# Attention and FFN over 32 batches: the next batch's normalised x is turned and moved between the second norm's blocks and the probabilities' blocks, and gets a block buffer of its own

## The chip, the cores and the metric

One core of a Trainium2 chip runs the whole program in one launch. The metric is the time of that launch on the device in microseconds, lower is better. The kernel before takes 1920.61 us (median of 3 runs, 1919.59 to 1921.64).

## The reference, cut to what matters

```
def layernorm(x): m, v = mean(x), var(x); return (x - m) / sqrt(v + 1e-5)
# x, ctx: [32, 512, 512] f32; Wq, Wk, Wv, W: [512, 512]
q = layernorm(x) @ Wq.T + bq;  k = ctx @ Wk.T + bk;  v = ctx @ Wv.T + bv
x = x + softmax(q @ k.T) @ v                  # per batch, no scale
Wl = up_aux @ (lora_up @ (lora_down @ down_aux))
x = x + layernorm(x) @ W.T + b + layernorm(x) @ Wl.T
```

## The kernel before, in words

The weights are folded once at the start: M = Wq^T Wk, and W + Wl. After that each of the 32 batches (512 rows, 4 tiles of 128) is five 512x512x512 products on TensorE: `g` (M with the normalised x, transposed), `scores` (g with the context), `v`, `output` (probabilities with v) and `ffn` (the second norm with W + Wl). Each operand is split into a high and a low fp32r part, and a tile's product is 12 matmuls (4 chunks of the contraction, times hi*hi, lo*hi, hi*lo). So a batch is 5 x 4 x 12 = 240 matmuls of 128x512.

A step `b` issues on TensorE (PE): g(0..3) and v(0) of batch b, scores(0..3), v(1..3), then ffn(0..3) of batch b-1, then output(0..3) of batch b. g and v share two banks (`bank_gv`), output and ffn two others (`bank_af`). So v(0) waits until VectorE has taken `gT_lo` of g(2) out of its bank, and output(0) until VectorE has added ffn(2) to x (`y_of`, L667). g(0) waits chunk by chunk for `xnT_lo`.

ScalarE (ACT) writes the high parts (`hi_of_g`, `hi_of_v`, ...), the exponentials and the two norms' rows (`norm_of_x` L329 for batch b+1, `norm_of_x1` L374 for batch b or b-1). VectorE (DVE) writes the low parts that come out of banks, the row maxima, the norms' statistics, the residual sums (`x1` L716, `y` L667), the low part of the probabilities (`lo_of_p`), `dot_of_x` (L642: a row's product with a vector u, which corrects the softmax's maximum) and the block transposes (`turn`, L646). GpSimd (POOL) writes the low parts of ctx, xnT and x1T, which it reads from SBUF, adds the two bias rows to x, and makes the norms' `rstd` and `offset`. `offset` of the first norm (L517) needs the statistics of all four tiles.

Three operands have to be transposed per batch: the normalised x of the next batch (`xnT`), the probabilities (`pT`) and the second norm's rows (`x1T`). DVE transposes 32x32 blocks into a block buffer, and 16 DMAs per operand on the SyncE queue (`move_blocks`) put the blocks where they belong, in `xnT_lo`, `pT_lo`, `x1T_lo`. Then `hi_of_*` and `lo_of_*` split them. `x_blocks` serves both xnT and x1T, and `p_blocks` the probabilities. In a step the queue moves x1T, then pT, then xnT.

The order on every engine is the order in which the code is written, in `step`; engines meet by semaphores alone, and a wait holds everything behind it on that engine. Batches 1 to 30 run in a loop of ten passes, three batches to a pass.

Of the kernel before, what the change touches and what calls it, by code (L numbers as in the profile page):

```python
# [17 lines left out]
def xattn_ffn_kernel(nc, x, ctxT, wq, wk, wkT, wvT, wT, bq, bk_column, bk, bv, b_ffn,  # L18
# [11 lines left out]
    with ExitStack() as stack:  # L30
# [29 lines left out]
        p_blocks = sb("p_blocks", [P, NQ, NT, NT, Q])  # L60
        x_blocks = sb("x_blocks", [P, NQ, NT, NT, Q])
# [11 lines left out]
        wkT_raw = p_blocks[:, :, :, :, :].rearrange("p d c j r -> p d (c j r)")  # L73
        spare = x_blocks[:, :, :, :, :].rearrange("p d c j r -> p d (c j r)")
# [156 lines left out]
        def _(sp):  # L231
# [46 lines left out]
            def step(third, slot, first=False, last=False):  # L278
# [10 lines left out]
                if not first:  # L289
                    sp.wait_ge(x1_turned, count(b - 1, NT - 1))  # L290
                    move_blocks(x_blocks, x1T_lo, x1T_in)
                if not last:
                    sp.wait_ge(ctx_lo_set, count(b, NT - 1))
                    load_ctx(b + 1)
                if not first:
                    sp.wait_ge(p_turned, count(b - 1, NT - 1))
                    move_blocks(p_blocks, pT_lo, pT_in)
                if not last:
                    sp.wait_ge(g_done, count(b, NT - 1))
                    sp.wait_ge(xn_turned, count(b, NT - 1))  # L300
                    move_blocks(x_blocks, xnT_lo, xnT_in)
# [12 lines left out]
        def _(act):  # L314
# [3 lines left out]
            def norm_of_x(b, slot, j, first=False):  # L318
# [4 lines left out]
                else:  # L323
                    act.wait_ge(offset_set, b + 1)
                    act.wait_ge(dot_set, count(b, NT - 1))
# [51 lines left out]
            def step(third, slot, first=False, last=False):  # L377
# [50 lines left out]
                if first:  # L428
                    act.wait_ge(ctx_in, DMA)
                    for c in range(NT):  # L430
                        hi_of_ctx(b, c)
                hi_of_g(2)
                hi_of_g(3)
# [4 lines left out]
                elif not last:  # L438
                    norm_of_x(b + 1, next_slot, 0)
                    norm_of_x(b + 1, next_slot, 1)  # L440
# [13 lines left out]
                if not first and not last:  # L454
                    norm_of_x(b + 1, next_slot, 2)
# [5 lines left out]
                elif not last:  # L461
                    norm_of_x(b + 1, next_slot, 3)
                hi_of_v(2)
                if first:
                    first_hi_of_p(2)
                    norm_of_x(b + 1, next_slot, 2)
                hi_of_v(3)
# [10 lines left out]
                if not last:  # L478
# [19 lines left out]
        def _(pool):  # L498
# [76 lines left out]
            def step(third, slot, first=False, last=False):  # L575
                b = third * 3 + slot
                next_slot, past_slot = (slot + 1) % 3, (slot + 2) % 3
                if first:
# [4 lines left out]
                    pool.wait_ge(bias_in, 2 * DMA)  # L583
                else:
                    for j in range(NT):
                        add_b(b - 1, past_slot, j)
                if not last:
                    rstd_of_x(b + 1)
                    q_dot_bk_of(b + 1, next_slot)
                for j in range(NT):  # L590
                    add_bv(b, slot, j)
                if not first:
                    for c in range(NT):
                        lo_of_x1(b - 1, c)
                if not last:
                    for c in range(NT):
                        lo_of_ctx(b + 1, c)
                    lo_of_xn(b + 1, 0)
                rstd_of_x1(b, 0)
                if not last:  # L600
                    lo_of_xn(b + 1, 1)
                rstd_of_x1(b, 1)
                if not last:
                    lo_of_xn(b + 1, 2)
                    lo_of_xn(b + 1, 3)
                rstd_of_x1(b, 2)
                rstd_of_x1(b, 3)
# [6 lines left out]
        def _(dve):  # L614
# [22 lines left out]
            def dot_of_x(b, slot, j):  # L637
                if j:
                    dve.wait_ge(dot_set, count(b, j - 1))
                elif not (isinstance(b, int) and b == 0):  # L640
                    dve.wait_ge(dot_set, count(b - 1, NT - 1))
# [7 lines left out]
            def turn_p(b, j):  # L649
                dve.wait_ge(p_set, count(b, j))  # L650
                turn(p_blocks, j, row[:, j % 2, :], p_turned)

            def turn_xn(b, j):
                dve.wait_ge(xn_set, count(b, j))
                turn(x_blocks, j, row[:, 2 + j % 2, :], xn_turned)

            def turn_x1(b, j):
                dve.wait_ge(xn1_set, count(b, j))
                if j == 0:

                    dve.wait_ge(xnT_in, (b + 1) * MOVES)
                turn(x_blocks, j, row[:, j % 2, :], x1_turned)
# [65 lines left out]
            def step(third, slot, first=False, last=False):  # L728
# [31 lines left out]
                def stats_and_dot(j):  # L760
                    if not last:
                        stats_of_x(b + 1, next_slot, j)
                        dot_of_x(b + 1, next_slot, j)

                def turn_next(j):
                    if not last:
                        if j == 0 and not first:

                            dve.wait_ge(x1T_in, b * MOVES)
# [322 lines left out]
```

## Time and profile before

| | before |
|---|---|
| median of the runs | 1920.61 us |
| the profiled execution, its own time | 1916.23 us |
| its span (first to last instruction) | 1914.3 us |
| PE busy | 1822.0 us (95%) |
| DVE / ACT / POOL busy | 1184.7 / 745.4 / 978.9 us |
| DMA, mean busy share | about 0.45 on the one queue, 205.53 MB in all |
| mean granted TensorE clock | 0.986 |

Busy time of PE is the union of its matmuls' spans, so it also holds time in which matmuls run slowly. Idle time of another engine costs nothing unless PE waits for it. The columns of the trace's views are told where its rows stand.

### The profile page before, as it was taken

How to read it: one execution, taken by the hardware profiler on the slowest of the kernel's cores; microseconds unless marked ns; L12 is line 12 of the kernel's file. 1: busy time of each engine (PE TensorE's matmuls, PEld its weight loads, DVE VectorE, ACT ScalarE, POOL GpSimd, SP SyncE). 2: the span in 40 equal slices, each digit the busy share in tenths (PEclk: the TensorE clock that was granted, in tenths of full speed). 3: DMA queues.
4: the chain of work that ended last, by engine and by line, in shares of the span. 5: the costliest groups of instructions: out<-in, count | busy, mean ns of one | idle time of the engine just before them, and what ended most of it. 6: DMA issues, size and time to landing. Idle time of an engine off the chain costs nothing.

```text
span 1914.3 us, 26081 instructions
## 1 busy us (share of the span) xinstructions
PE 1822.0 (95%) x7820; PEld 1468.7 (77%) x7820; DVE 1184.7 (62%) x2713; ACT 745.4 (39%) x1313; POOL 978.9 (51%) x1094
## 2 busy tenths in 40 slices
PE   7899999999999999999999999999999999999998
PEld 5677778777788777788777787777787777787787
DVE  5666555666656666556666655665656666556654
ACT  5344343443343433343433443433434433434431
POOL 3365454555454555454654554654545554545551
PEclk8989999999999999999999999999999999999999
DMA  5234544444444445444445454445444445444432
GB/s 182 64 90 114 123 99 108 100 113 117 107 113 110 94 113 123 101 119 89 113 108 130 98 122 82 113 114 110 112 107 101 110 118 110 110 110 99 113 74 66
DMA packets 843235, 205.53 MB, mean 107 GB/s; under 512 B 790794, under 2 KB 790794, under 8 KB 843168
## 3 DMA queue, kind: packets, MB, share of 16 engines
q1 hardware_dynamic: 843168, 204.90, 45.5%
q14 instruction: 57, 0.47, 0.1%
q8 instruction: 10, 0.16, 0.0%
HBM read 73.71 MB, written 33.55 MB: 56 GB/s over the span
## 4 chain that ended last, share of the span: by engine, by line
PE 42%; issue 26%; DVE 15%; POOL 12%; ACT 3%; SPq 1%; DMA 0%; DVEq 0%; POOLq 0%; ACTq 0%
PE bank_af L876 5%; PE bank_af L878 5%; PE bank_af L877 5%; PE bank_gv L876 5%; PE bank_gv L877 5%; PE bank_gv L878 5%; POOL ctx_lo L533 4%; PE bank_s L878 4%; PE bank_s L876 4%; PE bank_s L877 4%; POOL x1T_lo L543 3%; DVE stats L719 2%; DVE x_sb L716 2%; DVE stats L628 2%; DVE gT_lo L734 2%
## 5 line engine op out<-in xcount | busy, mean ns | idle before, releaser
L538 POOL TENSOR_TENSOR xnT_lo<-xnT_lo,xnT_hi 128x512 fp32r<-128x512 f32 x124 | 158.5, 1289 | 367.1 <-ACT xnT_hi L416 367.1
L876 PE MATMUL bank_gv<-xnT_hi,m_hi 128*128 128x512 f32 x512 | 216.1, 422 | 69.7 <-DVE gT_lo L734 41.3
L533 POOL TENSOR_TENSOR ctx_lo<-ctx_raw,ctx_hi 128x512 fp32r<-128x512 f32 x128 | 163.0, 1308 | 231.7 <-ACT ctx_hi L316 231.7
L646 DVE STREAM_TRANSPOSE x_blocks<-row 128x512 f32<-128x512 f32 x248 | 172.8, 697 | 129.2 <-ACT row L374 100.8
L620 DVE TENSOR_TENSOR v_lo<-bank_gv,v_hi 128x512 fp32r<-128x512 f32 x128 | 88.4, 691 | 218.5 <-ACT v_hi L388 218.5
L876 PE MATMUL bank_af<-v_hi,pT_hi 128*128 128x512 f32 x512 | 200.9, 392 | 8.0 <-DVE v_lo L620 5.4
L877 PE MATMUL bank_gv<-xnT_lo,m_hi 128*128 128x512 f32 x512 | 205.7, 402 | 0.0
L878 PE MATMUL bank_gv<-xnT_hi,m_lo 128*128 128x512 f32 x512 | 205.3, 401 | 0.0
L876 PE MATMUL bank_af<-wf_hi,x1T_hi 128*128 128x512 f32 x512 | 200.0, 391 | 1.9 <-DVE x1T_lo L620 1.9
L877 PE MATMUL bank_af<-v_lo,pT_hi 128*128 128x512 f32 x512 | 200.0, 391 | 0.0
L878 PE MATMUL bank_af<-v_hi,pT_lo 128*128 128x512 f32 x512 | 200.0, 391 | 0.0
L878 PE MATMUL bank_af<-wf_hi,x1T_lo 128*128 128x512 f32 x512 | 199.7, 390 | 0.0
L877 PE MATMUL bank_af<-wf_lo,x1T_hi 128*128 128x512 f32 x512 | 199.7, 390 | 0.0
L876 PE MATMUL bank_gv<-wv_hi,ctx_hi 128*128 128x512 f32 x512 | 199.6, 390 | 0.0
L876 PE MATMUL bank_s<-ctx_hi,gT_hi 128*128 128x512 f32 x512 | 199.3, 389 | 0.0
L878 PE MATMUL bank_gv<-wv_hi,ctx_lo 128*128 128x512 f32 x512 | 199.2, 389 | 0.0
L877 PE MATMUL bank_gv<-wv_lo,ctx_hi 128*128 128x512 f32 x512 | 199.2, 389 | 0.0
L878 PE MATMUL bank_s<-ctx_hi,gT_lo 128*128 128x512 f32 x512 | 199.2, 389 | 0.0
L877 PE MATMUL bank_s<-ctx_lo,gT_hi 128*128 128x512 f32 x512 | 199.2, 389 | 0.0
L876 PEld LDWEIGHTS bank_gv<-xnT_hi,m_hi 128*128 128x128 f32 x512 | 99.2, 194 | 129.3 <-DVE gT_lo L734 54.8
L416 ACT ACTIVATE xnT_hi<-xnT_lo 128x512 fp32r<-128x512 f32 x124 | 68.1, 620 | 268.8 <-DMA xnT_lo<-x_blocks 268.8
L563 POOL TENSOR_TENSOR x_sb<-x_sb,b_rows 128x512 f32<-128x512 f32 x128 | 169.8, 1359 | 2.3 <-issue 2.3
(118 smaller groups left out, 3653.9 us busy)
## 6 DMA issues: line engine op xcount, KB each, us to landing
x_sb<-in_x SPq DMA_DIRECT2D x128, 256.0 KB, 3.2
ctx_raw<-in_ctxT SPq DMA_DIRECT2D x32, 1024.0 KB, 5.4
out<-x_sb SPq DMA_DIRECT2D x128, 256.0 KB, 2.2
xnT_lo<-x_blocks SPq DMA_DIRECT2D x496, 64.0 KB, 2.1
x1T_lo<-x_blocks SPq DMA_DIRECT2D x496, 64.0 KB, 2.1
pT_lo<-p_blocks SPq DMA_DIRECT2D x496, 64.0 KB, 2.1
x_sb<-in_wq SPq DMA_DIRECT2D x4, 256.0 KB, 5.1
x_sb<-in_wk SPq DMA_DIRECT2D x4, 256.0 KB, 5.5
```

The lines of the kernel that those rows point to most:

```text
L416: act.activation(xnT_hi[:, c, :], full(xnT_lo[:, c, :]), ACT.Identity).then_inc(xnT_hi_set, 1)
L533: pool.tensor_tensor(ctx_lo[:, c, :], ctx_raw[:, c, :], full(ctx_hi[:, c, :]), ALU.subtract).then_inc(ctx_lo_set, 1)
L538: pool.tensor_tensor(xnT_lo[:, c, :], full(xnT_lo[:, c, :]), full(xnT_hi[:, c, :]), ALU.subtract).then_inc(xnT_lo_set, 1)
L543: pool.tensor_tensor(x1T_lo[:, c, :], full(x1T_lo[:, c, :]), full(x1T_hi[:, c, :]), ALU.subtract).then_inc(x1T_lo_set, 1)
L563: pool.tensor_tensor(x_sb[:, slot, j, :], x_sb[:, slot, j, :], b_rows[:, :], ALU.add).then_inc(x1b_set, 1)
L620: dve.tensor_tensor(lo, whole, full(hi), ALU.subtract).then_inc(done, 1)
L628: dve.bn_stats(stats[:, j, :], x_sb[:, slot, j, :]).then_inc(stats_set, 1)
L646: dve.transpose(blocks[:, :, :, j, :], source.rearrange("p (c d r) -> p d c r", d=NQ, r=Q)).then_inc(done, 1)
L716: dve.scalar_tensor_tensor(x_sb[:, slot, j, :], bank_af[j % 2][:, :], inv_sum[:, j:j + 1], x_sb[:, slot, j, :], ALU.mult, ALU.add).then_in ...
L876: pe.matmul(bank_[:, :], l_hi, r_hi, start=(c == 0), stop=False)
L877: pe.matmul(bank_[:, :], l_hi, r_lo, start=False, stop=False)
L878: last = pe.matmul(bank_[:, :], l_lo, r_hi, start=False, stop=(c == NT - 1))
```

## The change

The block buffers are renamed and used otherwise: `rows_blocks` serves x1T and pT in turn, `xn_blocks` the normalised x alone. SyncE's queue moves x1T, then xnT, then pT, and the load of the next context moves ahead of all three. The four turns of the next batch's x on DVE move from between the maxima and the v splits to behind lo_of_g(2), lo_of_g(3) and lo_of_v(0). For that the four `norm_of_x` of ACT move ahead of hi_of_g(2) (the first), ahead of hi_of_g(3) (two) and ahead of hi_of_v(0) (the last). DVE takes the statistics of x without the dots, two tiles at a time, and the four dots come after lo_of_v(1), (2) and (3). ACT splits xnT behind hi_of_v(2) and no longer at the end of the step. POOL splits xnT between x1T and ctx, makes `q_dot_bk` after it, and has the four `rstd` of the second norm in one piece at the end. Two waits guard the shared buffer, one the own buffer, and the dots wait for xn_turned. The loop body still holds three batches and the same matmuls.

The diff (context lines shortened):

```diff
@@ -57,8 +57,9 @@
-        p_blocks = sb("p_blocks", [P, NQ, NT, NT, Q])
-        x_blocks = sb("x_blocks", [P, NQ, NT, NT, Q])
+        rows_blocks = sb("rows_blocks", [P, NQ, NT, NT, Q])
+        xn_blocks = sb("xn_blocks", [P, NQ, NT, NT, Q])
@@ -286,19 +287,18 @@
                         load_x(b + 1, (slot + 1) % 3, j)
-                if not first:
-                    sp.wait_ge(x1_turned, count(b - 1, NT - 1))
-                    move_blocks(x_blocks, x1T_lo, x1T_in)
-                if not last:
                     sp.wait_ge(ctx_lo_set, count(b, NT - 1))
...
                 if not first:
-                    sp.wait_ge(p_turned, count(b - 1, NT - 1))
-                    move_blocks(p_blocks, pT_lo, pT_in)
+                    sp.wait_ge(x1_turned, count(b - 1, NT - 1))
+                    move_blocks(rows_blocks, x1T_lo, x1T_in)
                 if not last:
...
                     sp.wait_ge(xn_turned, count(b, NT - 1))
-                    move_blocks(x_blocks, xnT_lo, xnT_in)
+                    move_blocks(xn_blocks, xnT_lo, xnT_in)
+                if not first:
+                    sp.wait_ge(p_turned, count(b - 1, NT - 1))
+                    move_blocks(rows_blocks, pT_lo, pT_in)
                 if not first:
@@ -322,7 +322,7 @@
                     act.wait_ge(offset_set, b + 1)
-                    act.wait_ge(dot_set, count(b, NT - 1))
+                    act.wait_ge(dot_set, count(b - 1, NT - 1))
                     if j >= 2:
@@ -429,15 +429,19 @@
                         hi_of_ctx(b, c)
+                elif not last:
+                    norm_of_x(b + 1, next_slot, 0)
                 hi_of_g(2)
+                if not first and not last:
+                    norm_of_x(b + 1, next_slot, 1)
+                    norm_of_x(b + 1, next_slot, 2)
                 hi_of_g(3)
...
                 elif not last:
-                    norm_of_x(b + 1, next_slot, 0)
-                    norm_of_x(b + 1, next_slot, 1)
+                    norm_of_x(b + 1, next_slot, 3)
                 hi_of_v(0)
@@ -451,19 +455,18 @@
                 probabilities(3)
-                if not first and not last:
-                    norm_of_x(b + 1, next_slot, 2)
                 hi_of_v(1)
...
                     norm_of_x(b + 1, next_slot, 1)
-                elif not last:
-                    norm_of_x(b + 1, next_slot, 3)
                 hi_of_v(2)
...
                     norm_of_x(b + 1, next_slot, 2)
+                elif not last:
+                    for c in range(NT):
+                        hi_of_xn(c)
                 hi_of_v(3)
@@ -475,7 +478,7 @@
                         hi_of_p(c)
-                if not last:
+                if first:
                     for c in range(NT):
@@ -581,30 +584,30 @@
                     pool.wait_ge(bias_in, 2 * DMA)
+                    for j in range(NT):
+                        add_bv(b, slot, j)
+                    rstd_of_x(b + 1)
                 else:
...
                         add_b(b - 1, past_slot, j)
+                    if not last:
+                        rstd_of_x(b + 1)
+                    for j in range(NT):
+                        add_bv(b, slot, j)
+                    for c in range(NT):
+                        lo_of_x1(b - 1, c)
+                    if not last:
+                        for c in range(NT):
+                            lo_of_xn(b + 1, c)
                 if not last:
-                    rstd_of_x(b + 1)
                     q_dot_bk_of(b + 1, next_slot)
+                    for c in range(NT):
+                        lo_of_ctx(b + 1, c)
+                if first:
+                    for c in range(NT):
+                        lo_of_xn(b + 1, c)
                 for j in range(NT):
-                    add_bv(b, slot, j)
-                if not first:
-                    for c in range(NT):
-                        lo_of_x1(b - 1, c)
-                if not last:
-                    for c in range(NT):
-                        lo_of_ctx(b + 1, c)
-                    lo_of_xn(b + 1, 0)
-                rstd_of_x1(b, 0)
-                if not last:
-                    lo_of_xn(b + 1, 1)
-                rstd_of_x1(b, 1)
-                if not last:
-                    lo_of_xn(b + 1, 2)
-                    lo_of_xn(b + 1, 3)
-                rstd_of_x1(b, 2)
-                rstd_of_x1(b, 3)
+                    rstd_of_x1(b, j)
@@ -638,7 +641,8 @@
                 elif not (isinstance(b, int) and b == 0):
-                    dve.wait_ge(dot_set, count(b - 1, NT - 1))
+                    dve.wait_ge(xn_turned, count(b - 1, NT - 1))
                 dve.tensor_tensor_reduce(row[:, 2 + j % 2, :], x_sb[:, slot, j, :], u_rows[:, :], 1.0, 0.0,
@@ -648,18 +652,21 @@
                 dve.wait_ge(p_set, count(b, j))
-                turn(p_blocks, j, row[:, j % 2, :], p_turned)
+                if j == 0:
+                    dve.wait_ge(x1T_in, b * MOVES)
+                turn(rows_blocks, j, row[:, j % 2, :], p_turned)
...
                 dve.wait_ge(xn_set, count(b, j))
-                turn(x_blocks, j, row[:, 2 + j % 2, :], xn_turned)
+                turn(xn_blocks, j, row[:, 2 + j % 2, :], xn_turned)
...
                 dve.wait_ge(xn1_set, count(b, j))
-                if j == 0:
-                    dve.wait_ge(xnT_in, (b + 1) * MOVES)
-                turn(x_blocks, j, row[:, j % 2, :], x1_turned)
+                if j == 0 and not (isinstance(b, int) and b == 0):
+                    dve.wait_ge(pT_in, b * MOVES)
+                turn(rows_blocks, j, row[:, j % 2, :], x1_turned)
@@ -757,16 +764,22 @@
-                def stats_and_dot(j):
+                def stats_of_next(j):
                     if not last:
+                        if j == 0:
+                            dve.wait_ge(q_dot_set, b + 1)
                         stats_of_x(b + 1, next_slot, j)
+                def dot_of_next(j):
+                    if not last:
                         dot_of_x(b + 1, next_slot, j)
...
-                            dve.wait_ge(x1T_in, b * MOVES)
+                            dve.wait_ge(xnT_in, b * MOVES)
                         if j == 0 and first:
@@ -778,14 +791,16 @@
                     turn_x1(b - 1, 3)
-                    stats_and_dot(0)
+                    stats_of_next(0)
+                    stats_of_next(1)
                 else:
...
                 if not first:
-                    stats_and_dot(1)
+                    stats_of_next(2)
+                    stats_of_next(3)
                 else:
@@ -793,24 +808,25 @@
                 if not first:
-                    stats_and_dot(2)
+                    turn_next(0)
                 lo_of_g(3)
                 if not first:
-                    stats_and_dot(3)
+                    turn_next(1)
                 else:
...
                     split_of_wf()
+                else:
+                    turn_next(2)
+                    turn_next(3)
                 maximum(0)
...
                     turn_p(b, 0)
-                    turn_next(0)
                 maximum(2)
...
                     turn_p(b, 1)
-                    turn_next(1)
                 else:
@@ -821,21 +837,26 @@
                     for j in range(NT):
-                        stats_and_dot(j)
+                        stats_of_next(j)
                     turn_next(0)
...
                 else:
-                    turn_next(2)
+                    dot_of_next(0)
                 lo_of_v(2)
...
                 else:
-                    turn_next(3)
+                    dot_of_next(1)
+                    dot_of_next(2)
                 lo_of_v(3)
...
                     turn_next(3)
+                    for j in range(NT):
+                        dot_of_next(j)
+                else:
+                    dot_of_next(3)
                 for j in range(NT):
```

ACT in the loop, around the high parts of g. Before (`gT_hi` is hi_of_g, `row<-x_sb` at L374 norm_of_x1 and at L329 norm_of_x, `v_hi` hi_of_v):

```order
L382 REGISTER_ALU
L383 ACTIVATE gT_hi<-bank_gv,g_bias 128x512
L382 REGISTER_ALU
L383 ACTIVATE gT_hi<-bank_gv,g_bias 128x512 x2
L324 REGISTER_ALU
L325 ISA
L329 ACTIVATE row<-x_sb,offset,rstd 128x512 x2
L388 ACTIVATE v_hi<-bank_gv 128x512
```

The same place of ACT after:

```order
L383 ACTIVATE gT_hi<-bank_gv,g_bias 128x512
L324 REGISTER_ALU
L325 REGISTER_ALU
L329 ACTIVATE row<-x_sb,offset,rstd 128x512
L382 REGISTER_ALU
L383 ACTIVATE gT_hi<-bank_gv,g_bias 128x512
L329 ACTIVATE row<-x_sb,offset,rstd 128x512 x2
L383 ACTIVATE gT_hi<-bank_gv,g_bias 128x512
L329 ACTIVATE row<-x_sb,offset,rstd 128x512
L388 ACTIVATE v_hi<-bank_gv 128x512
```

Before, hi_of_g(1), (2) and (3) follow each other and two norms come behind them. After, one norm stands ahead of hi_of_g(2), two ahead of hi_of_g(3), one behind it.

POOL in the loop, from the last splits of ctx on. Before (`xnT_lo` the splits of xnT, the 128x1 `rstd` and `offset` the second norm's):

```order
L533 TENSOR_TENSOR ctx_lo<-ctx_raw,ctx_hi 128x512 x2
L538 TENSOR_TENSOR xnT_lo<-xnT_lo,xnT_hi 128x512
L548 TENSOR_TENSOR rstd<-var_eps,minus_half 128x1
L552 TENSOR_TENSOR offset<-minus_mean,rstd 128x1
L538 TENSOR_TENSOR xnT_lo<-xnT_lo,xnT_hi 128x512
```

After, from the last splits of xnT on (line numbers of the changed file):

```order
L541 TENSOR_TENSOR xnT_lo<-xnT_lo,xnT_hi 128x512 x2
L524 TENSOR_TENSOR q_mean<-minus_mean,sum_u 128x4
L527 TENSOR_TENSOR q_centred<-q_mean,dot_u 128x4
L529 TENSOR_TENSOR q_scaled<-q_centred,rstd 128x4
L531 TENSOR_TENSOR q_dot_bk<-q_scaled,bqbk 128x4
L536 TENSOR_TENSOR ctx_lo<-ctx_raw,ctx_hi 128x512 x4
L551 TENSOR_TENSOR rstd<-var_eps,minus_half 128x1
L555 TENSOR_TENSOR offset<-minus_mean,rstd 128x1
```

The splits of xnT and the four small q operations moved ahead of the splits of ctx, and the second norm's rstd no longer alternates with the splits of xnT.

## Rows read from the trace of the kernel before

**Rows 1.** What PE waited for in all: line, releaser, us in total, times, longest.

```profile
PE bank_gv L876 <- DVE gT_lo L734: 41.3, 29, 2.4
PE bank_gv L876 <- POOL xnT_lo L538: 26.6, 63, 5.1
```

**Rows 2.** PE's timeline: start us, us, engine line op, operands, [idle before <-releaser].

```profile
159.24 0.39 PE L876 MATMUL bank_gv<-xnT_hi,m_hi 128*128 128x512 f32 x1
...
1837.74 0.39 PE L876 MATMUL bank_gv<-xnT_hi,m_hi 128*128 128x512 f32 x1
```

**Rows 3.** PE's timeline, one batch (g from 913.55, v(0) at 927.05).

```profile
913.55 0.39 PE L876 MATMUL bank_gv<-xnT_hi,m_hi 128*128 128x512 f32 x1
...
915.47 0.50 PE L876 MATMUL bank_gv<-xnT_hi,m_hi 128*128 128x512 f32 x1 [0.41 <-POOL xnT_lo L538]
...
924.20 0.50 PE L876 MATMUL bank_gv<-xnT_hi,m_hi 128*128 128x512 f32 x1 [1.07 <-DVE gT_lo L734]
...
927.05 0.39 PE L876 MATMUL bank_gv<-wv_hi,ctx_hi 128*128 128x512 f32 x1
...
940.65 0.39 PE L876 MATMUL bank_gv<-wv_hi,ctx_hi 128*128 128x512 f32 x1
```

**Rows 4.** PE's timeline, the end of that batch: output(0), and the next g(0).

```profile
959.70 0.39 PE L876 MATMUL bank_af<-v_hi,pT_hi 128*128 128x512 f32 x1
...
970.59 0.39 PE L876 MATMUL bank_gv<-xnT_hi,m_hi 128*128 128x512 f32 x1
```

**Rows 5.** PE's timeline after longer waits, in batches 4 and 1.

```profile
284.26 0.73 PE L876 MATMUL bank_gv<-xnT_hi,m_hi 128*128 128x512 f32 x1 [2.18 <-DVE gT_lo L734]
284.78 0.63 PE L877 MATMUL bank_gv<-xnT_lo,m_hi 128*128 128x512 f32 x1
...
99.08 0.79 PE L876 MATMUL bank_gv<-xnT_hi,m_hi 128*128 128x512 f32 x1 [5.10 <-POOL xnT_lo L538]
```

**Rows 6.** DVE's timeline, the same batch: x1 of tile 3, then the g stage.

```profile
916.32 0.71 DVE L716 SCALAR_TENSOR_TENSOR x_sb<-bank_af,inv_sum,x_sb 128x512 f32<-128x512 f32 x1
...
920.77 0.65 DVE L628 BATCH_NORM_STATS2 stats<-x_sb 128x6 f32<-128x512 f32 x1
...
921.94 1.53 DVE L642 CUSTOM_DVE_ANT_0 row<-x_sb,u_rows 128x512 f32<-128x512 f32 x1
...
923.41 0.74 DVE L734 SCALAR_TENSOR_TENSOR gT_lo<-bank_gv,g_bias,gT_hi 128x512 fp32r<-128x512 f32 x1
...
928.96 0.68 DVE L628 BATCH_NORM_STATS2 stats<-x_sb 128x6 f32<-128x512 f32 x1
```

**Rows 7.** ACT's timeline, the same batch: hi_of_g(1), norm_of_x(0) and (1), hi_of_p.

```profile
920.45 0.69 ACT L383 ACTIVATE gT_hi<-bank_gv,g_bias 128x512 fp32r<-128x512 f32 x1 [0.35 <-PE bank_gv L878]
...
932.11 1.52 ACT L329 ACTIVATE row<-x_sb,offset,rstd 128x512 f32<-128x512 f32 x2 [4.17 <-POOL offset L517]
...
955.65 2.20 ACT L403 ACTIVATE pT_hi<-pT_lo 128x512 fp32r<-128x512 f32 x4 [3.96 <-DMA pT_lo<-p_blocks]
```

**Rows 8.** DVE's timeline, a batch that begins a pass of the loop.

```profile
1152.17 0.71 DVE L646 STREAM_TRANSPOSE x_blocks<-row 128x512 f32<-128x512 f32 x1 [2.91 <-issue]
```

**Rows 9.** The SyncE queue's timeline: the moves of pT and xnT.

```profile
943.44 10.70 SPq L250 DMA_DIRECT2D pT_lo<-p_blocks  x16
954.24 10.68 SPq L250 DMA_DIRECT2D xnT_lo<-x_blocks  x16
```

**Rows 10.** DVE's timeline at the end of the ffn: lo_of_p, y(2).

```profile
956.32 2.50 DVE L620 TENSOR_TENSOR pT_lo<-pT_lo,pT_hi 128x512 fp32r<-128x512 f32 x4 [1.17 <-ACT pT_hi L403]
958.73 0.68 DVE L667 TENSOR_TENSOR x_sb<-bank_af,x_sb 128x512 f32<-128x512 f32 x1
```

**Rows 11.** POOL's timeline, the same batch: splits of ctx.

```profile
950.21 5.05 POOL L533 TENSOR_TENSOR ctx_lo<-ctx_raw,ctx_hi 128x512 fp32r<-128x512 f32 x4 [7.09 <-ACT ctx_hi L316]
```

**Rows 12.** DVE and POOL side by side near the start.

```profile
14.33 1.77 DVE L620 TENSOR_TENSOR v_lo<-x_sb,v_hi 128x512 fp32r<-128x512 f32 x1
...
12.15 3.40 POOL L508 TENSOR_TENSOR v_lo<-x_sb,v_hi 128x512 fp32r<-128x512 f32 x2
```

More of the change, by code:

```diff
@@ L72, in xattn_ffn_kernel @@
         bq_rows, bk_rows = b_rows[:, :], bv_rows[:, :]
-        wkT_raw = p_blocks[:, :, :, :, :].rearrange("p d c j r -> p d (c j r)")
-        spare = x_blocks[:, :, :, :, :].rearrange("p d c j r -> p d (c j r)")
+        wkT_raw = rows_blocks[:, :, :, :, :].rearrange("p d c j r -> p d (c j r)")
+        spare = xn_blocks[:, :, :, :, :].rearrange("p d c j r -> p d (c j r)")
         up_sb, t1_sb, t2_sb = spare[0:UDIM, 0, :], spare[0:RANK, 1, :], spare[0:UDIM, 2, :]
@@ L586, in step @@
                         add_b(b - 1, past_slot, j)
-                if not last:
-                    rstd_of_x(b + 1)
-                    q_dot_bk_of(b + 1, next_slot)
-                for j in range(NT):
-                    add_bv(b, slot, j)
-                if not first:
+                    if not last:
+                        rstd_of_x(b + 1)
+                    for j in range(NT):
+                        add_bv(b, slot, j)
                     for c in range(NT):
                         lo_of_x1(b - 1, c)
+                    if not last:
+                        for c in range(NT):
+                            lo_of_xn(b + 1, c)
                 if not last:
+                    q_dot_bk_of(b + 1, next_slot)
                     for c in range(NT):
                         lo_of_ctx(b + 1, c)
-                    lo_of_xn(b + 1, 0)
-                rstd_of_x1(b, 0)
-                if not last:
-                    lo_of_xn(b + 1, 1)
-                rstd_of_x1(b, 1)
-                if not last:
-                    lo_of_xn(b + 1, 2)
-                    lo_of_xn(b + 1, 3)
-                rstd_of_x1(b, 2)
-                rstd_of_x1(b, 3)
+                if first:
[3 more added lines that the diff above has]
+                    rstd_of_x1(b, j)
             every_batch(pool, step)
@@ L838, in step @@
                     turn_next(3)
+                    for j in range(NT):
+                        dot_of_next(j)
+                else:
+                    dot_of_next(3)
                 for j in range(NT):
```

## The prediction

> **What bounds the kernel now.** I read the page's busy shares first (PE is busy for 95% of the span, no other engine above 62%), then the list of what PE waited for, then PE's timeline over one batch, and from each wait the timelines of DVE, ACT, POOL and the queue beside it. The kernel is PE plus PE's waits. Two waits make nearly all of them [rows 1]: for `gT_lo` from DVE, and for `xnT_lo` from POOL.
>
> One batch shows where. Matmuls follow each other every 0.227 us (v(0) at 927.05 to v(1) at 940.65 is 60 matmuls in 13.60 us [rows 3]). 240 of them are 54.4 us. From g(0) to v(0) stand 48 matmuls, 10.89 us, but that stretch (I call it the head) takes 13.50 us: 2.6 are lost at chunks 2 and 3 of g(0), for `xnT_lo`, and at g(3), for `gT_lo` of g(1) [rows 3]. From v(0) to the next g(0) (the tail) it is 970.59 - 927.05 = 43.54 us, which is 192 matmuls with nothing lost [rows 3, 4]. Over batches 2 to 30, 29 of them, the mean is (1837.74 - 159.24) / 29 = 57.88 us [rows 2]. It is above 57.05 because every third batch begins a pass of the loop: DVE then starts 2.9 us late [rows 8], the wait for `gT_lo` grows to about 2.2 us, and mostly the clock falls behind it.
>
> That fall is a price of its own. After waits of about 1.1 us matmuls stay at 0.39 us (0.50 for the first), the 2.4 GHz level. After the 2.18 us of batch 4 they take 0.63, the 1.2 GHz level, with a pitch of 0.43 instead of 0.23, and after 5.10 us the same [rows 3, 5]. Eight matmuls run so in batch 4, so 8 x 0.20 = 1.6 us.
>
> **What the change takes away.** The moves of xnT no longer come last. Before, they are issued from 954.24 to 964.9 and landed in time for 966.4 or so, and POOL still had to split them as g(0) began [rows 9]. After, they stand between x1T and pT, so g(0) finds `xnT_lo` ready: about 1.0 us a batch. POOL's rstd of the second norm no longer stands behind a split of xnT, so DVE's x1 of tile 3 starts at the end of output(3), not 2.8 us after g(0) began [rows 6]. From there to stats(0) of the next x are 920.77 - 916.32 = 4.45 us [rows 6], so stats(0) starts some 4.9 us after g(0), not 7.2. With the first dot (1.53 us beside POOL, [rows 6]) gone from in front of it, but stats(1) (1.17 us) there, lo_of_g(1) starts at about 7.3 and ends at 8.05, and g(3) would start at 8.17. So the wait at g(3) goes, 1.2 us with its restart. Together this is the 2.6 us of the head, plus the clock's falls. That is everything that there is to win.
>
> **What it adds: a norm in front of hi_of_g(2).** v(0) writes the bank of g(2), so it waits for lo_of_g(2), and that for hi_of_g(2). On ACT norm_of_x(0) now stands ahead of it. It waits for `offset`, which needs the statistics of all four tiles of the next x, and two of these stand on DVE behind lo_of_g(1). Times from g(0):
>
> - lo_of_g(1) starts at 7.3; its pitch to the next instruction is 0.66, so stats(2) starts at 7.98 and stats(3) 1.17 later, at 9.15. (0.66 and 1.17 are start to start in DVE's timeline, 923.41 and 920.77 to the next [rows 6].)
> - From the start of stats(3) to the start of norm_of_x(0), through POOL's rstd and offset, it was 932.11 - 928.96 = 3.15 us [rows 6, 7]. POOL's additions to x (from about 3.0, 5.5 us) are through by then. So norm_of_x(0) starts at 12.30.
> - Half of 1.52 us per norm [rows 7], then hi_of_g(2) at 13.0, 0.69 us [rows 7], then lo_of_g(2), 0.74 us [rows 6]: done at 14.50, and v(0) starts at 14.55.
>
> PE would have started it at 10.89. The wait costs 3.66 us, with 0.11 us of restart (0.34 to the next matmul, not 0.23). Its bounds: if DVE took lo_of_g(1) the moment hi_of_g(1) ended, all this would be 1.0 us earlier, 2.7 us; if stats(0) came as late as before, 2 us later, 5.7 us. I take 3.8. Before, the norms stood behind all four hi_of_g, and their wait of 4.17 us [rows 7] held only hi_of_v(0), which had slack.
>
> At a pass's start DVE is 2.9 us late [rows 8], of which 2.05 reach v(0) (the rest lay in DVE's waits); over 9 of 29 batches 0.6 us. The head is then 10.89 + 3.77 + 0.64 = 15.3 us.
>
> **The clock in the tail.** PE sits idle for 3.5 us before v(0), between the 2.18 us after which it fell and the 5.10 us after which it fell [rows 5]. I take a fall in nearly every batch, 1.7 us: 1.6 as in batch 4, with some longer. Bounds: nothing (should the 1.1 us waits be the nearer pattern), and 3 us, since after 5.10 us it stayed low for longer. The Trainium skill's "TensorE: Matmul & The Clock Gate", Part 1, says that the throttled clock is the default and that activity releases it; by that rule every longer wait is paid twice, as rows 5 agree, where a sum by waits alone would give 1.7 less per batch.
>
> **The queue and the bank of output(0).** Output(0) waits for y(2) on DVE, which stands behind lo_of_p(0..3), behind the landing of pT. Before, y(2) ended at 959.41 and output(0) started at 959.70: 0.3 us of slack [rows 4, 10]. Now xnT is moved first. Its fourth turn stands behind lo_of_v(0), and norm_of_x(3) ahead of hi_of_v(0), so it is turned at 21.3 to 21.8, the 16 moves take 10.8 us [rows 9] and pT starts at 32.1 to 32.6. The scores of this batch end such that pT could start 2.8 us after v(1), as before [rows 3, 9]. With the clock's fall v(1) is at 29.9, and the queue costs nothing; without it v(1) is at 28.3 and pT is 1.1 us late, 0.9 of it paid. pT is in ACT's hands 12.2 us after its first move (955.65 - 943.44 [rows 7, 9]), lo_of_p starts at 45.5, and output(0) could start at 48.9.
>
> **A collision on SBUF.** lo_of_p takes 2.50 us for four [rows 10], with POOL idle: its splits of ctx ended at 955.26 [rows 11]. Now POOL splits xnT first (from 36.7, the arrival of hi_of_xn behind hi_of_v(2)), while DVE makes dots 1 to 3; then the four q operations (1.1 us) wait for dot 3 (done at about 42.4), and ctx is split from about 44 to 50. lo_of_p falls into it. Where both engines work on two SBUF operands, DVE's low part took 1.77 us and POOL's 1.70 each, instead of 0.6 and 1.26; the dot of 1.53 us fell beside POOL as well [rows 6, 12]. So three of the four lo_of_p take about 1.6 us, they end at 50.9, y(2) at 51.6, and output(0) waits 2.7 us, with 0.4 for a clock that falls behind part of these waits. Bounds: 0 (no slowdown), and 4.5 (all four slow and the clock down each time). The dots' own slowdown puts y(0) at 43.4, just ahead of ffn(2) at 43.5: nothing, at most 1 us. The skill's "SBUF — State Buffer", section "Who interferes with whom", says that a DVE instruction with two SBUF inputs contends with a GpSimd instruction that reads SBUF. Rows 12 agree; its exclusive lock, each waiting for the other's whole instruction, would give the same 2.7 us.
>
> Everything else moves beside PE's work: the loads of x and ctx start after the last store, at about 55, and are needed at 62 or later; the guard waits on the shared buffer were met long before.
>
> **The sum.** After, a batch takes 15.3 + 43.54 + 1.7 + 2.7 + 0.4 = 63.6 us, against 57.88: 5.8 us more, over batches 1 to 30 174 us. Batch 0 and 31 change by about 1 us each way. The profiled execution spans 1914.3 us (1916.23 by its own time, 4.4 us below the median); the difference is put on the median, which becomes 1920.6 + 174 = 2095 us.
>
> **Rivals.** (a) The wait at v(0) and the clock's fall come, but not the collision: lo_of_p and ctx's splits miss each other, or slow each other little. Then 15.3 + 43.54 + 1.7 = 60.5 us, 79 us more: 2000. For it: y(2) has slack without it when the clock falls. Against it: the overlap is over 3 us wide. (b) The same, and the clock stays up as well: 59.8 with 0.9 for the queue, 1978. Against it rows 5. (c) The waits feed each other: the clock stays low for longer after v(0) (3 us) and falls at output(0) each time (1.6): 66.4 us, 2175. (d) Not slower: lo_of_g(2) is ready less than 2.6 us after 10.89, because the statistics of the next x are early enough on DVE. That is the point from which it decides. It would need norm_of_x(0) at 11.1, so lo_of_g(1) at 6.1, when hi_of_g(1) itself ends at 6.3. Even there a batch is 57.1 plus 0.3, about 1907. (e) The move doesn't matter because x1T or the stores hold the queue: excluded, since x1T's moves end near 16, before xnT is turned.
>
> **How the numbers follow.** The forecast 0.52, (a) 0.20, (b) 0.08, (c) 0.14, (d) 0.06, half of it within 0.2% of 1920.6, which is what measurements of this kernel can tell. The forecast's own range is 2050 to 2130. The range of 8 in 10 takes in (a) and most of (c): 1990 to 2160. Faster 0.03, same 0.03, slower 0.94.
>
> **What would show it.** PE's waits: `xnT_lo` gone but for batch 1, and `gT_lo` as the releaser of the first matmul of v(0) (about 3.5 us, 30 times), not of g(3). ACT: norm_of_x(0) idle before, ended by POOL's offset, and hi_of_g(2) right behind. Clock below 0.98 on average. DVE: lo_of_p four in over 4.5 us and POOL's splits of ctx beside it, then PE's output(0) waiting for x_sb L667's successor for over 2 us. If v(0) starts within 13.5 us of g(0), the forecast is wrong at its root; if output(0) waits less than 1 us, (a) holds.

## The result, and the profile after

The changed kernel takes 2113.66 us (median of 4 runs, 2112.46 to 2115.84), against 1920.1 for the kernel before in the runs beside it: a ratio of 1.101, 95% interval 1.0991 to 1.1029. It is 10% slower. The forecast was 2095 us, in a range of 1990 to 2160.

PE does the same 7820 matmuls. What it waited for, in all (line, releaser, us, times, longest), in the changed kernel:

```profile
PE bank_gv L897 <- DVE gT_lo L741: 113.3, 49, 3.6
PE bank_af L897 <- DVE x_sb L674: 82.4, 31, 2.9
...
PE bank_gv L897 <- POOL xnT_lo L541: 4.5, 1, 4.5
```

Of [rows 1] the wait for `xnT_lo` has gone from 63 times to one. The wait for `gT_lo` went from 41.3 to 113.3 us, and a wait for `x_sb` (y(2), in front of output(0)) of 82.4 us is new: it is there in all batches from 1 on. PE's timeline over batch 15, whose g(0) starts at 1007.06:

```profile
1021.35 0.47 PE L897 MATMUL bank_gv<-wv_hi,ctx_hi 128*128 128x512 f32 x1 [3.15 <-DVE gT_lo L741]
...
1023.12 0.63 PE L897 MATMUL bank_gv<-wv_hi,ctx_hi 128*128 128x512 f32 x1
...
1058.57 0.50 PE L897 MATMUL bank_af<-v_hi,pT_hi 128*128 128x512 f32 x1 [2.71 <-DVE x_sb L674]
...
1060.55 0.63 PE L898 MATMUL bank_af<-v_lo,pT_hi 128*128 128x512 f32 x1
...
1071.18 0.39 PE L897 MATMUL bank_gv<-xnT_hi,m_hi 128*128 128x512 f32 x1
```

v(0) starts 14.29 us after g(0) (13.50 before, [rows 3]), output(0) 51.51 us after it, and the batch takes 64.12 us. Behind both waits matmuls take 0.63 us, the 1.2 GHz level, as in [rows 5]. The page's mean granted clock fell from 0.986 to 0.949.

Why v(0) is late is in ACT's and DVE's timelines of the same batch:

```profile
1012.70 0.69 ACT L383 ACTIVATE gT_hi<-bank_gv,g_bias 128x512 fp32r<-128x512 f32 x1 [1.33 <-PE bank_gv L899]
1019.03 0.81 ACT L329 ACTIVATE row<-x_sb,offset,rstd 128x512 f32<-128x512 f32 x1 [5.64 <-POOL offset L520]
1019.75 0.67 ACT L383 ACTIVATE gT_hi<-bank_gv,g_bias 128x512 fp32r<-128x512 f32 x1
...
1014.38 0.74 DVE L741 SCALAR_TENSOR_TENSOR gT_lo<-bank_gv,g_bias,gT_hi 128x512 fp32r<-128x512 f32 x1
...
1020.45 0.75 DVE L741 SCALAR_TENSOR_TENSOR gT_lo<-bank_gv,g_bias,gT_hi 128x512 fp32r<-128x512 f32 x1 [2.98 <-ACT gT_hi L383]
```

After hi_of_g(1) ACT sits idle for 5.64 us in front of norm_of_x(0), for POOL's offset. hi_of_g(2) stands right behind it, DVE idles 2.98 us for that, and v(0) starts 0.15 us after lo_of_g(2) ends. norm_of_x(0) starts 11.97 us after g(0); the prediction had 12.30.

Why output(0) is late, in the same batch (the queue, ACT, DVE, POOL):

```profile
1028.53 10.68 SPq L251 DMA_DIRECT2D xnT_lo<-xn_blocks  x16
1039.44 10.69 SPq L251 DMA_DIRECT2D pT_lo<-rows_blocks  x16
...
1051.64 2.20 ACT L403 ACTIVATE pT_hi<-pT_lo 128x512 fp32r<-128x512 f32 x4 [3.95 <-DMA pT_lo<-rows_blocks]
...
1052.31 5.60 DVE L623 TENSOR_TENSOR pT_lo<-pT_lo,pT_hi 128x512 fp32r<-128x512 f32 x4 [1.16 <-ACT pT_hi L403]
1057.83 1.28 DVE L674 TENSOR_TENSOR x_sb<-bank_af,x_sb 128x512 f32<-128x512 f32 x2
...
1043.49 6.41 POOL L541 TENSOR_TENSOR xnT_lo<-xnT_lo,xnT_hi 128x512 fp32r<-128x512 f32 x4 [4.40 <-ACT xnT_hi L416]
...
1050.84 5.92 POOL L536 TENSOR_TENSOR ctx_lo<-ctx_raw,ctx_hi 128x512 fp32r<-128x512 f32 x4
```

lo_of_p takes 5.60 us where it took 2.50 [rows 10]. POOL's splits of ctx, 5.05 us at 950.21 and done before lo_of_p began [rows 11], now run from 1050.84 to 1056.76, beside it, and take 5.92. An lo_of_v that lay wholly beside a split of xnT, and single instructions of the two engines in the collision:

```profile
1046.97 0.68 DVE L623 TENSOR_TENSOR v_lo<-bank_gv,v_hi 128x512 fp32r<-128x512 f32 x1
...
1053.34 1.75 POOL L536 TENSOR_TENSOR ctx_lo<-ctx_raw,ctx_hi 128x512 fp32r<-128x512 f32 x1
1053.86 1.78 DVE L623 TENSOR_TENSOR pT_lo<-pT_lo,pT_hi 128x512 fp32r<-128x512 f32 x1
1055.05 1.72 POOL L536 TENSOR_TENSOR ctx_lo<-ctx_raw,ctx_hi 128x512 fp32r<-128x512 f32 x1
1055.56 1.75 DVE L623 TENSOR_TENSOR pT_lo<-pT_lo,pT_hi 128x512 fp32r<-128x512 f32 x1
```

Those with both operands in SBUF alternate and both engines' take longer; the one that reads a bank and one SBUF operand keeps its 0.68 us. The queue isn't it in this batch: pT is moved at 1039.44, 0.03 us after its last turn.

Averaged over batches 2 to 30 of PE's timeline, against the prediction's terms:

| us per batch | before | predicted | after |
|---|---|---|---|
| g(0) to v(0) | 14.30 | 15.3 | 14.97 |
| v(0) to ffn(0), 21.76 of work: the clock | 21.76 | 23.5 | 23.33 |
| ffn(0) to output(0), 10.88 of work: the wait | 10.93 | 13.6 | 13.77 |
| output(0) to the next g(0), 10.88 of work: the clock | 10.89 | 11.3 | 12.41 |
| the batch | 57.88 | 63.6 | 64.47 |

Batch 1 stands apart. It took 60.2 us and takes 72.3. Here POOL splits all four of xnT before any rstd of the second norm, and xnT itself arrives late, as in the kernel before:

```profile
97.20 4.98 POOL L541 TENSOR_TENSOR xnT_lo<-xnT_lo,xnT_hi 128x512 fp32r<-128x512 f32 x4 [4.09 <-ACT xnT_hi L416]
102.13 0.55 POOL L551 TENSOR_TENSOR rstd<-var_eps,minus_half 128x1 f32<-128x1 f32 x1
...
103.83 0.71 DVE L650 STREAM_TRANSPOSE rows_blocks<-row 128x512 f32<-128x512 f32 x1 [12.62 <-ACT row L374]
...
110.48 0.50 PE L897 MATMUL bank_gv<-xnT_hi,m_hi 128*128 128x512 f32 x1 [3.58 <-DVE gT_lo L741]
```

DVE sat idle for 12.62 us in front of turn_x1(0), and PE waited 3.58 us in front of g(2), besides the wait at v(0).

### The profile page after: what moved, and what is told of

It reads as the page before. It is cut to its first block and busy times, and to the rows that moved or that the text cites. A ratio compares the mean times of both kernels' runs of the same rounds, so it can differ in the third digit from the quotient of the medians.

```text
span 2114.0 us, 26122 instructions
## 1 busy us (share of the span) xinstructions
PE 1895.1 (90%) x7820; PEld 1523.9 (72%) x7820; DVE 1340.3 (63%) x2713; ACT 744.6 (35%) x1313; POOL 1028.0 (49%) x1094
## 5 line engine op out<-in xcount | busy, mean ns | idle before, releaser
L546 POOL TENSOR_TENSOR x1T_lo<-x1T_lo,x1T_hi 128x512 fp32r<-128x512 f32 x124 | 157.7, 1295 | 309.2 <-ACT x1T_hi L412 309.2
L897 PE MATMUL bank_gv<-wv_hi,ctx_hi 128*128 128x512 f32 x512 | 218.4, 426 | 94.5 <-DVE gT_lo L741 94.5
L897 PE MATMUL bank_af<-v_hi,pT_hi 128*128 128x512 f32 x512 | 222.6, 435 | 85.8 <-DVE x_sb L674 82.4
L551 POOL TENSOR_TENSOR rstd<-var_eps,minus_half 128x1 f32<-128x1 f32 x128 | 70.2, 549 | 457.9 <-DVE var_eps L730 457.9
L374 ACT ACTIVATE row<-x_sb,offset,rstd 128x512 f32<-128x512 f32 x128 | 104.1, 814 | 495.7 <-POOL offset L555 495.7
L541 POOL TENSOR_TENSOR xnT_lo<-xnT_lo,xnT_hi 128x512 fp32r<-128x512 f32 x124 | 197.3, 1625 | 136.1 <-ACT xnT_hi L416 136.1
L899 PE MATMUL bank_gv<-wv_hi,ctx_lo 128*128 128x512 f32 x512 | 217.4, 425 | 0.0
L650 DVE STREAM_TRANSPOSE rows_blocks<-row 128x512 f32<-128x512 f32 x248 | 174.8, 705 | 46.7 <-ACT row L374 24.5
L898 PE MATMUL bank_s<-ctx_lo,gT_hi 128*128 128x512 f32 x512 | 199.7, 390 | 0.0
L897 PEld LDWEIGHTS bank_gv<-wv_hi,ctx_hi 128*128 128x128 f32 x512 | 105.6, 206 | 129.3 <-issue 107.1
L536 POOL TENSOR_TENSOR ctx_lo<-ctx_raw,ctx_hi 128x512 fp32r<-128x512 f32 x128 | 187.6, 1497 | 21.3 <-ACT ctx_hi L316 21.3
```

The costliest lines, as they stand in the source:

```text
L374: act.activation(row[:, j % 2, :], x_sb[:, slot, j, :], ACT.Identity, bias=offset1[:, j:j + 1], scale=rstd1[:, j:j + 1]).then_inc(xn1_set, 1)
L536: pool.tensor_tensor(ctx_lo[:, c, :], ctx_raw[:, c, :], full(ctx_hi[:, c, :]), ALU.subtract).then_inc(ctx_lo_set, 1)
L541: pool.tensor_tensor(xnT_lo[:, c, :], full(xnT_lo[:, c, :]), full(xnT_hi[:, c, :]), ALU.subtract).then_inc(xnT_lo_set, 1)
L546: pool.tensor_tensor(x1T_lo[:, c, :], full(x1T_lo[:, c, :]), full(x1T_hi[:, c, :]), ALU.subtract).then_inc(x1T_lo_set, 1)
L551: pool.tensor_tensor(rstd1[:, j:j + 1], var_eps1[:, j:j + 1], minus_half[:, :], ALU.pow).then_inc(rstd1_set, 1)
L650: dve.transpose(blocks[:, :, :, j, :], source.rearrange("p (c d r) -> p d c r", d=NQ, r=Q)).then_inc(done, 1)
```

## The experiments

All times stand beside the kernel before on the same chip: 1917.91 us for the first four runs, 1918.36 for the last four.

**1. The norms behind hi_of_g(3) again (ACT alone).**

```diff
-                elif not last:
-                    norm_of_x(b + 1, next_slot, 0)
                 hi_of_g(2)
-                if not first and not last:
-                    norm_of_x(b + 1, next_slot, 1)
-                    norm_of_x(b + 1, next_slot, 2)
                 hi_of_g(3)
...
                 elif not last:
-                    norm_of_x(b + 1, next_slot, 3)
+                    for j in range(NT):
+                        norm_of_x(b + 1, next_slot, j)
                 hi_of_v(0)
```

Expected:

> The changed kernel with one edit on ACT: the four norm_of_x stand behind hi_of_g(3) again. Theory A (the wait at v(0) is made by norm_of_x(0) ahead of hi_of_g(2)): v(0) starts 10.9 us after g(0) in two of three batches instead of 14.3, the clock doesn't fall there, and the wait before output(0) stays at about 3 us, since it has another cause; about 4.5 us less per batch, near 1975 us. Rival B (the statistics or POOL's additions to x hold the head, ACT's order only passes it on): v(0) stays at 13 us or later, over 2060 us.

Measured: 1965.59 us, ratio 1.0253 (1.0226 to 1.0280), 148 us less than the changed kernel. v(0) starts 11.2 us after g(0) in two of three batches, and matmuls behind it run at full clock. PE's waits in this run:

```profile
PE bank_af L893 <- DVE x_sb L670: 87.0, 31, 3.0
PE bank_gv L893 <- DVE gT_lo L737: 17.3, 19, 3.4
```

The wait for `gT_lo` fell from 113.3 to 17.3 us, and that for `x_sb` stayed. So the wait at v(0) is made by the norm ahead of hi_of_g(2), the only one of the four that stands ahead of what v(0) waits for, and not by the statistics or POOL's additions in themselves, but for the last 0.3 us (experiment 4). The clock fell behind output(0) in 15 of 29 batches instead of 25, 0.6 us per batch less; that is what the expectation did not have.

The 2.9 us before output(0) are not made up as in the changed kernel. The scores end earlier, so the moves of pT begin 1.2 us after its last turn, when those of xnT end, and two of lo_of_p are slowed and not three (in batch 8 they take 1.65, 1.77, 0.68 and 0.68 us).

**2. POOL splits only 64 of the 512 columns of ctx.** The kernel leaves out the low part of the other columns: from batch 2 on they keep batch 1's values (not batch 0's, as the expectation has it). The order stays.

```diff
-            def lo_of_ctx(b, c):
+            def lo_of_ctx(b, c, n=512):
...
-                        lo_of_ctx(b + 1, c)
+                        lo_of_ctx(b + 1, c, 512 if first else 64)
```

> The changed kernel, but POOL splits only 64 of the 512 columns of ctx from batch 1's on (the other columns of ctx_lo keep batch 0's values, so part of the computation is left out). Order, queue and waits are unchanged. Theory A (the wait before output(0) is lo_of_p slowed by POOL's splits of ctx): lo_of_p takes 2.5 us for four instead of 5.6, the wait before output(0) of 2.7 us goes and with it one fall of the clock; 2.7 + 1.5 = 4.2 us less per batch, near 1985 us. Rival B (pT lands late since xnT is moved first): the wait stays at 2 us or more, over 2080 us. The wait at v(0) stays at 3.2 us under both.

Measured: 1990.51 us, ratio 1.0380 (1.0358 to 1.0402). DVE's lo_of_p, one instruction (min/median/max ns), in the changed kernel:

```profile
L623 DVE TENSOR_TENSOR pT_lo<-pT_lo,pT_hi x124: 676/1660/1812, 153.0 to 2083.3; 128x512 fp32r<-128x512 f32 x124
```

and with the cut splits, with PE's wait for `x_sb`:

```profile
L623 DVE TENSOR_TENSOR pT_lo<-pT_lo,pT_hi x124: 682/685/695, 153.2 to 1958.1; 128x512 fp32r<-128x512 f32 x124
...
PE bank_gv L897 <- DVE gT_lo L741: 112.6, 49, 3.5
...
PE bank_af L897 <- DVE x_sb L674: 5.3, 9, 0.7
```

The wait fell from 82.4 to 5.3 us, and the one at v(0) stayed. The queue, unchanged, is not what made it.

**3. The same without leaving work out: POOL's order.**

```diff
-                    if not last:
-                        for c in range(NT):
-                            lo_of_xn(b + 1, c)
                 if not last:
-                    q_dot_bk_of(b + 1, next_slot)
                     for c in range(NT):
                         lo_of_ctx(b + 1, c)
-                if first:
+                    q_dot_bk_of(b + 1, next_slot)
+                    if not first:
+                        pool.wait_ge(pT_lo_set, count(b, NT - 1))
                     for c in range(NT):
                         lo_of_xn(b + 1, c)
```

> The changed kernel with POOL's order alone changed: ctx is split ahead of q_dot_bk and xnT, and the splits of xnT wait until lo_of_p is done. The same work as the changed kernel. Theory A: POOL is idle while lo_of_p runs, so it takes 2.5 us, and the wait before output(0) goes as with the cut splits of ctx; near 1985 us. Rival B (the queue's order): the wait stays, over 2080 us. If the later splits of xnT are late for g(0), a wait for xnT_lo appears there; theory A expects none (they end at about 53 of 60 us).

Measured: 1989.49 us, ratio 1.0373 (1.0352 to 1.0394), the same as with the cut, with all the work done. PE's waits for `x_sb` were these:

```profile
PE bank_af L895 <- DVE x_sb L672: 8.9, 12, 1.5
```

No wait for `xnT_lo` came in its place. Ten of the twelve waits that are left, nine of about 0.65 us and one of 1.5, stand in the ten batches from 2 to 30 whose clock did not fall behind v(0): there the scores are done earlier, and the moves of pT begin only when those of xnT end.

**4. Both, and y(2) ahead of lo_of_p on DVE.**

```diff
                     y_of(b - 1, past_slot, 1)
+                    y_of(b - 1, past_slot, 2)
                     for c in range(NT):
                         lo_of_p(c)
-                    y_of(b - 1, past_slot, 2)
```

> Both edits (norms behind hi_of_g(3) on ACT; POOL splits ctx, then q_dot_bk, then xnT behind lo_of_p), and y(2) ahead of lo_of_p on DVE. If both waits have the causes of theory A and the clock's falls follow the waits, PE runs at 54.4 us a batch plus some 0.6 for the loop's passes: (64.5 - 55.2) x 30 = 280 us less, near 1840 us, faster than the kernel before. If the waits only move (a wait for pT behind xnT in the queue, or for xnT_lo at g(0)), 1900 us or more.

Measured: 1847.30 us, ratio 0.9633 (0.9613 to 0.9653): 3.7% faster than the kernel before, though it holds the change under study (the fast version, below). Its largest waits of PE:

```profile
PE bank_gv L891 <- DVE gT_lo L735: 19.2, 19, 4.5
PE bank_gv L919 <- POOL v_lo L507: 8.4, 1, 8.4
```

A batch takes 55.5 us on average; two of three run in 54.83, and the one that begins a pass of the loop in about 57. From v(0) to the next g(0) it is the work alone, but for 0.1 us. What is left in the head of the two, 11.22 us for 10.88 of work, is a last wait for lo_of_g(2), too short for the list. Batch 11, g(0) at 661.25:

```profile
669.61 0.69 ACT L383 ACTIVATE gT_hi<-bank_gv,g_bias 128x512 fp32r<-128x512 f32 x1 [2.03 <-PE bank_gv L893]
...
670.41 0.68 DVE L625 BATCH_NORM_STATS2 stats<-x_sb 128x6 f32<-128x512 f32 x1
...
671.58 0.74 DVE L735 SCALAR_TENSOR_TENSOR gT_lo<-bank_gv,g_bias,gT_hi 128x512 fp32r<-128x512 f32 x1
...
672.47 0.47 PE L891 MATMUL bank_gv<-wv_hi,ctx_hi 128*128 128x512 f32 x1
```

hi_of_g(2) is done at 670.30, but two statistics of the next x, stats(2) and stats(3), stand ahead on DVE; lo_of_g(2) ends at 672.32, and v(0) starts 0.15 us behind it, as in the changed kernel. So the two waits and the clock behind them were the loss, and without them the changed order is faster than the kernel before. The three edits were not tried on the kernel before, so how much of the 3.7% is the change's own and how much theirs is not shown.

**5. Useless products in the wait of v(0).**

```diff
                 def v(j):
+                    if j == 0 and not first and not last:
+                        pe.wait_ge(p_set, count(b - 1, NT - 1))
+                        for i in range(13):
+                            pe.matmul(bank_s[3][:, :], m_hi[:, 0, 0:P], xnT_hi[:, 0, :], start=True, stop=True)
```

> The changed kernel with 13 useless products put in front of v(0) on PE in batches 1 to 30 (into the idle bank of scores(3), 0.227 us each, 2.95 us); all real work and all waits stay. It fills most of the 3.2 us wait. Theory A (the clock falls because PE sits idle there, and costs 1.6 us beside the wait): from v(0) to scores(0) it is 2.8 us instead of 4.4 in nearly all batches; but without that fall pT is late behind xnT by 0.65 us, and the collision before output(0) stays; so about 1 to 1.5 us less per batch, 2070 to 2085 us, with 390 more matmuls. Rival B (the slow matmuls come with the phase of the batch, not with the idle time): the same 2113 us or more by some us.

Measured: 2078.32 us, ratio 1.0839 (1.0820 to 1.0857). 390 more matmuls, 35 us less. PE's timeline around v(0) of batch 11:

```profile
749.26 3.11 PE L978 MATMUL bank_s<-xnT_hi,m_hi 128*128 128x512 f32 x13
752.59 0.47 PE L897 MATMUL bank_gv<-wv_hi,ctx_hi 128*128 128x512 f32 x1 [0.21 <-DVE gT_lo L741]
752.90 0.39 PE L898 MATMUL bank_gv<-wv_lo,ctx_hi 128*128 128x512 f32 x1
```

v(0) starts at the same 14.30 us after g(0), but behind it the matmuls stay at 0.39 us, in all 29 batches from 2 to 30, where the clock fell in 27 of 29. From v(0) to ffn(0) it is 21.87 us instead of 23.33. So the clock fell for PE's idleness, and its price of about 1.5 us is separate from the wait's. A little of it came back: output(0) waited 2.9 us instead of 2.7.

**6. The fast version without y(2) ahead of lo_of_p.**

```diff
-                    y_of(b - 1, past_slot, 2)
                     for c in range(NT):
                         lo_of_p(c)
+                    y_of(b - 1, past_slot, 2)
```

> The fast version without its third edit: y(2) stands behind lo_of_p again. Theory A (the queue's order costs something once both other waits are gone: the moves of pT begin when those of xnT end): output(0) waits about 1 us for y(2) in every batch, 30 us over the fast version, near 1878 us, and the clock stays up. Rival B (the queue costs nothing): the same as the fast version within 5 us, 1847.

Measured: 1886.04 us, ratio 0.9831 (0.9808 to 0.9855), 39 us over the fast version. Output(0) waits for y(2) in each batch:

```profile
PE bank_af L891 <- DVE x_sb L668: 29.7, 31, 1.9
```

The queue and DVE in batch 9, whose g(0) starts at 562.18 (the second row is the last turn of the probabilities):

```profile
580.39 10.78 SPq L251 DMA_DIRECT2D xnT_lo<-xn_blocks  x16
589.14 0.71 DVE L644 STREAM_TRANSPOSE rows_blocks<-row 128x512 f32<-128x512 f32 x1 [0.23 <-ACT row L398]
591.21 10.73 SPq L251 DMA_DIRECT2D pT_lo<-rows_blocks  x16
```

The probabilities are turned at 589.85, and their moves begin 1.4 us later (1.2 to 1.4 in the batches), right behind those of xnT. That is the queue's own share. In the changed kernel it is hidden in the 27 batches whose clock falls behind v(0), since there the scores and the last turn come later too. Most of the 39 us are the waits, 0.94 per batch, and beyond them 0.16 per batch before and 0.20 behind output(0).

**7. The fast version with batch 0 mended**, and **8. the changed kernel with the same.** POOL makes rstd of x1 for tiles 0 and 1 ahead of the splits of xnT, and ACT norm_of_x1(0) and (1) ahead of hi_of_xn, in batch 0 alone.

```diff
+                    if first:
+                        rstd_of_x1(b, 0)
+                        rstd_of_x1(b, 1)
                     for c in range(NT):
                         lo_of_xn(b + 1, c)
-                for j in range(NT):
+                for j in range(2 if first else 0, NT):
                     rstd_of_x1(b, j)
```

and on ACT

```diff
-                if first:
-                    for c in range(NT):
-                        hi_of_xn(c)
                 norm_of_x1(b, slot, 0, last)
                 norm_of_x1(b, slot, 1, last)
+                if first:
+                    for c in range(NT):
+                        hi_of_xn(c)
```

> The fast version with batch 0's order mended: POOL makes rstd of x1 for tiles 0 and 1 ahead of the splits of xnT, and ACT norm_of_x1(0) and (1) ahead of hi_of_xn. Theory A (batch 1's long head comes from the four splits of xnT that stand ahead of all four rstd): the waits of 4.1 us before output(3) of batch 0 and 4.5 us before g(2) of batch 1 go or shrink below 1 us; 8 to 10 us less, near 1838 us. Rival B (xnT's moves themselves are late there): 1845 us or more.

> The changed kernel with the same mending of batch 0's order alone. Theory A: batch 1's head falls from 22.3 us toward 16, and with its falls of the clock 5 to 8 us go: near 2107 us. Rival B: no change, 2113 us.

Measured: 1840.65 us for the fast version, ratio 0.9595 (0.9579 to 0.9611), and 2109.36 for the changed one, ratio 1.0999 (1.0979 to 1.1019). The first is 6.6 us below the fast version, and the intervals of the two ratios just part; batch 1's head fell from 19.7 to 12.2 us, and the longest wait for `gT_lo` from 4.5 to 1.2 us:

```profile
PE bank_gv L894 <- DVE gT_lo L738: 15.1, 19, 1.2
```

The other wait did not go as expected: the one before output(3) of batch 0 was 4.1 us in the fast version, is 2.9 now, and was 2.7 in experiment 6 with batch 0 as it was. The second can't be told from the changed kernel by its time (the intervals overlap), but in its trace batch 1's head fell from 22.3 to 16.9 us, its wait in front of g(2) is gone, and the batch takes 66.4 us instead of 72.3. So batch 0's order is the cause of the long head; POOL's edit and ACT's were not tried apart. What it is worth in the whole time of the changed kernel, some 4 us by the medians, isn't resolved.

## Why the prediction was right, and where it was off

- **The wait at v(0)**: right. The chain lo_of_g(1), stats(2) and (3), offset, norm_of_x(0), hi_of_g(2), lo_of_g(2) is in the trace step by step; v(0) at 14.29 us was 14.55 in the prediction. The third of a microsecond that norm_of_x(0) comes earlier is POOL's rstd of x (128x4): 1.02 us in the median, where it had been 1.34. Experiment 1 takes the wait away by the ACT order alone.
- **The clock behind v(0)**: right, 1.57 us measured (v(0) to ffn(0)) for 1.7. Experiment 5 shows that idleness causes it.
- **The collision on SBUF**: right, a wait of 2.7 to 2.9 us for 2.7, lo_of_p 5.60 us for the predicted 5.4. Experiments 2 and 3 take it away in two ways. One lo_of_p took 1.66 us in the median and not 0.69. POOL slowed as well: 6.41 us for four splits beside the dots and 5.92 beside lo_of_p, where four splits of ctx alone took 5.05. Splits of POOL and lo_of_p follow each other in turn. The section "Who interferes with whom" of the Trainium skill's "SBUF — State Buffer" states such a conflict for a DVE instruction with two SBUF inputs against a POOL instruction that reads SBUF. The trace agrees on both sides: lo_of_v, with one input in a bank, kept 0.68 us all 30 times that it lay wholly within a split of POOL.
- **The clock behind output(0)**: wrong in size. The term was 0.4 us, for a fall in a part of the batches; it is 1.52 us, as the fall came in 25 of 29. That is 1.1 us a batch, 32 us in all. The prediction gave no row for 0.4, and its own [rows 5] show a fall behind 2.18 us. Rival (c) had this half, 1.6 us behind output(0) each time; its other half, a clock down for longer behind v(0), did not come (6 to 8 slow matmuls).
- **The head's extra for the loop's passes**: right, 2.0 to 2.3 us in every third batch, for 2.05.
- **Batch 1**: wrong. The prediction let batches 0 and 31 change by 1 us each and counted batch 1 as one of thirty. It takes 12.1 us more, of which 5.8 were counted. The step that failed is "POOL's rstd of the second norm no longer stands behind a split of xnT": in the loop, yes, but in batch 0 all four stand behind all four splits. Experiments 7 and 8 show it: with batch 0's order mended, the changed kernel's batch 1 takes 5.8 us less. Batch 31 went the other way: its stretch from g(0) to the end is 3.0 us shorter, 1.3 of it in the head, as it has no wait at v(0) and only 0.5 us before output(0).
- By the spans of the two profiled executions the change costs 2114.0 - 1914.3 = 199.7 us, for 174 forecast (by the medians, 193). The 26 us between are the clock behind output(0) (+32), batch 1 (+6), the wait before output(0) (+5), and on the other side the head (-10), the clock behind v(0) (-4) and batch 31 (-3). So part of the nearness is luck: terms that were 43 us too small stood against others that were 17 us too large.
- **Rivals**: (a), no collision, would have been 2000; experiments 2 and 3, which make it so, came to 1990. (b), the clock up as well, fails with the fall in 27 of 29 batches. (c)'s terms add up to 66.1 us a batch, about 2168, and not 66.4 and 2175. (d), not slower, needed norm_of_x(0) at 11.1 us; it started at 11.97, with v(0) 0.8 us later than before, and the collision on top. (e) is out as the prediction says: x1T's moves end 15.8 us after g(0), and xnT's begin at 21.5.

What each wait is worth isn't a plain sum: experiment 1 took 148 us off and experiment 3 124 us, 272 together; both edits in one kernel took 228 (experiment 6), and 266 with the third. Edits on one wait change the next one's slack: without the wait at v(0) and the fall behind it, the queue's 0.65 to 1 us appears.

## What to carry to other kernels

Moving a step off the path doesn't pay if one of its producers is put in front of an instruction that the bound engine waits for. Here a norm of 0.8 us held PE for 3.2 us, as it stood ahead of a bank's reader and waited itself. When work of VectorE and GpSimd is put elsewhere, look at which of the instructions that now run side by side read two SBUF operands, and put GpSimd's where VectorE has none. And a change that loses 10% may hold a gain: here two orders on ACT and POOL and one on DVE turned 1.101 into 0.963.

## What was not expected of the hardware

- The length of a wait alone doesn't tell whether PE's clock falls behind it. Behind the same 3.2 us at v(0) it fell in 27 of 29 batches of the changed kernel, 23 of experiment 2 and 19 of experiment 3. Behind 2.7 to 3.0 us before output(0) it fell in 25 of 29 in the changed kernel, 19 in experiment 5 and 15 in experiment 1. In the kernel before it fell in seven of nine batches behind 2.1 to 2.4 us, and the longest, 2.40, was one of the two that left it up. In experiment 6 it fell once, behind 1.95 us, and not behind the other 28, of 0.8 to 1.85. What decides at the same length stays open.
- A program may get faster by more matmuls: 390 useless ones took 35 us off.
